# Value bias by a repeating transfer, first input's upper rows on ScalarE, last residual added ahead on GpSimd

**Profiler page.** How to read it: one execution, slowest core, us unless ns; L and a number is a source line. 1 busy time by engine, 2 the same in 40 slices (tenths; PEclk the granted TensorE clock), 3 DMA queues, 4 the chain that set the end, 5 groups by cost and what they waited for, 6 DMA issues and landing times.

```text
span 289.2 us, 7531 instructions; the slowest of 8 cores (288.2 to 289.2 us)
## 1 busy us (share of the span) xinstructions
PE 270.5 (94%) x2796; PEld 188.7 (65%) x2796; DVE 221.8 (77%) x491; ACT 218.0 (75%) x528; POOL 148.0 (51%) x209
## 2 busy tenths in 40 slices
PE   8999998989899998999998999989999899989983
PEld 6665573458755586855686566966558775557982
DVE  1377747987778996799967889877999679977566
ACT  3598846786769977689967799766997759896473
POOL 9500094996037990169930579602799108894000
PEclk9999999999999999999999999999999999999998
DMA  6999500417101748005863028670059100294000
GB/s 165 280 303 294 180 2 0 117 30 169 55 0 43 195 122 223 18 2 129 209 184 107 0 52 216 172 186 1 2 141 222 35 2 0 73 221 116 2 0 18
DMA packets 17894, 31.00 MB, mean 107 GB/s; under 512 B 2881, under 2 KB 4673, under 8 KB 17858
## 3 DMA queue, kind: packets, MB, share of 16 engines
q1 hardware_dynamic: 17712, 30.48, 39.9%
q10 hardware_dynamic: 146, 0.04, 0.1%
HBM read 19.37 MB, written 0.13 MB: 67 GB/s over the span
## 4 chain that ended last, share of the span: by engine, by line
PE 60%; ACT 12%; DVE 12%; POOL 6%; issue 5%; SPq 2%; DMA 1%; DVEq 0%; ACTq 0%; POOLq 0%
PE psT L757 9%; PE psA L742 5%; PE psC L819 4%; PE psB L801 4%; POOL arena L569 4%; PE psB L781 4%; PE psC L757 4%; PE psA L781 3%; PE psC L658 3%; PE psC L751 3%; PE psB L742 2%; PE psA L801 2%; ACT arena L980 2%; PE psA L828 2%; ACT L888 2%
## 5 line engine op out<-in xcount | busy, mean ns | idle before, releaser
L569 POOL TENSOR_TENSOR arena<-arena 128x512 f32<-128x512 f32 x48 | 61.1, 1274 | 74.3 <-DVE arena L1204 74.2
L595 POOL TENSOR_TENSOR arena<-arena,rn 128x512 f32<-128x512 f32 x48 | 49.9, 1043 | 2.4
L757 PE MATMUL psT<-ident,arena 128*128 128x128 f32 x288 | 42.2, 276 | 2.0 <-POOL arena L595 2.0
L757 PEld LDWEIGHTS psT<-ident,arena 128*128 128x128 f32 x288 | 32.3, 141 | 15.7 <-POOL arena L595 6.3
L888 ACT ACT_TABLE_LOAD x25 | 32.1, 1283 | 3.0 <-DVE arena L1063 2.6
L1210 DVE TENSOR_REDUCE n<-arena 128x8 f32<-128x512 f32 x48 | 31.6, 677 | 0.6 <-ACT arena L980 0.5
L997 ACT COPY kT<-psT 64x512 f32<-64x512 f32 x48 | 27.9, 582 | 1.9 <-PE psT L757 1.7
L742 PE MATMUL psA<-wqkv,XS 128*128 128x512 f32 x48 | 25.6, 618 | 1.2 <-DVE XS L1262 0.6
L742 PE MATMUL psB<-wqkv,XS 128*128 128x512 f32 x48 | 25.1, 608 | 0.6 <-DVE arena L1204 0.6
L819 PEld LDWEIGHTS psC<-arena,rest 128*128 128x128 f32 x192 | 23.2, 192 | 2.6 <-issue 2.6
L751 PE MATMUL psC<-wqkv,XS 128*128 128x512 f32 x48 | 24.5, 593 | 0.0
(11 more groups left out here) (131 smaller groups left out, 611.5 us busy)
## 6 DMA issues: line engine op xcount, KB each, us to landing
wqkv<-wqkv_dram SPq DMA_DIRECT2D x36, 256.0 KB, 5.4
Vw<-arena SPq DMA_DIRECT2D x72, 128.0 KB, 2.4
rest<-rest_dram SPq DMA_DIRECT2D x12, 256.0 KB, 5.1
rest<-rest_dram SPq DMA_DIRECT2D x6, 341.0 KB, 7.4
Vw<-arena SPq DMA_DIRECT2D x24, 64.0 KB, 2.0
rest<-rest_dram SPq DMA_DIRECT2D x6, 192.0 KB, 4.0
scales<-scales_dram SPq DMA_DIRECT2D x1, 768.0 KB, 12.6
arena<-vw_dram SPq DMA_DIRECT2D x2, 256.0 KB, 6.9
```

Source lines behind the costliest of these rows:

```text
L569: nc.gpsimd.tensor_tensor(qs[t][j], qs[t][j], qc[t][j % 2], ALU.add).then_inc(added[t], 1)
L595: nc.gpsimd.tensor_tensor(heads(qs[t][j]), heads(qs[t][j]), rn[t][:, HALF_HEADS * j:HALF_HEADS * j + HALF_HEADS].unsqueeze(2) .to_broadcas ...
L757: mm = nc.tensor.transpose(bank[:, 128 * c:128 * c + 128], source[:, 128 * c:128 * c + 128], ident[:, :])
```

**Timings so far.**

- median of 3 runs: 292.55 us (292.15 to 292.8)
- the profiled execution: its own time, and its span: 291.0 us, 289.2 us
- spans of the 8 cores: 288.2 to 289.2 us
- granted TensorE clock: 0.995 to 0.999
- busy: PE, DVE, ACT, POOL: 94%, 77%, 75%, 51%
- chain that ended last: PE 60%, ACT 12%, DVE 12%, POOL 6%

**Computes.**

```python
x = L0_attn_x                                    # (8, 256, 128) float32
# attention, 16 heads of 64; softmax over the QUERY axis
v = einsum('bsd,hpd->bhsp', x, v_w) + v_b        # q, k alike
attn = softmax(scores, axis=2); out = concat @ l_w.T + l_b
x = layernorm(x + out)
x0 = x                                           # (name added here)
for i in range(6):                               # windowed attention, then a gated layer
    x = attn_layer(shift_tokens(x), ...) + x
    x = ffn_layer(shift_tokens(x), ...) + x      # ... @ W2 + b2
x = layernorm(x0 + x)
# shift_tokens: the upper 64 features are taken from the token before
```

**Modification.**

1. The value bias is brought to all 128 partitions by one transfer that repeats the row (4 KB in memory, 512 KB written), on SyncE's queue between the third and the fourth part of the query and key weights. The ones-matrix matmuls, their ScalarE stores, the clearing of the row and the waits for them are gone.
2. The upper rows of XS[0] are copied by ScalarE, the lower ones by VectorE; TensorE waits for both.
3. XR[5] + XS[0] is computed by GpSimd into XS[6]; VectorE's last step adds W2's product and b2 to that and writes y itself.
4. The first half of the value projection no longer waits for XS, which the projections before it have waited for.

```diff
-        vb_row = cT1[:, 0:INNER // TOKENS, :].rearrange("p c t -> p (c t)")
...
             load_qkw(2)
+            sp.dma_start(vb, d["vb"].partition_broadcast(PARTS)).then_inc(vb_in, 16)
             load_qkw(3)
...
+            def last_sum(t):
+
+                for k in reversed(range(t + 1)):
+                    pool.wait_ge(ln_in[k], LAYERS + 1)
+                for dst, a, b in zip(halves(XS, LAYERS, t), halves(XR, LAYERS - 1, t), halves(XS, 0, t)):
+                    last = nc.gpsimd.tensor_tensor(dst, a, b, ALU.add)
+                last.then_inc(last_ready[t], 1)
...
             over_beats(beat, lambda t, s: None)
+            for t in LAST_TILES:
+                last_sum(t)
...
-            def spread_vb(h):
-                pe.wait_ge(vb_in, 16)
-                nc.tensor.matmul(psAB[1][h][:, :], warm[:, :], vb_row[:, HALF * h:HALF * h + HALF], start=True, stop=True).then_inc(vb_spread, 1)
...
-                if s == 1:
-                    pe.wait_ge(vb_stored, 2)
...
             project1(0)
-            spread_vb(0)
             project1(1)
             values1(0)
-            spread_vb(1)
...
                     for k in reversed(range(t + 1)):
+                        if l == 0:
+                            pe.wait_ge(upper_ready[k], 1)
                         pe.wait_ge(xs_ready[k], l + 1)
...
             def project_v(l, t, h):
-                if h == 0:
-                    for k in range(t + 1):
-                        pe.wait_ge(xs_ready[k], l + 1)
-                else:
+                if h == 1:
                     pe.wait_ge(v_stored[t], 2 * l + 1)
...
-            def store_vb(h):
-                act.wait_ge(vb_spread, h + 1)
-                nc.scalar.copy(vb[:, HALF * h:HALF * h + HALF], psAB[1][h][:, :]).then_inc(vb_stored, 1)
...
-            act.wait_ge(vb_cleared, 1)
-            nc.scalar.dma_start(vb_row[0:1, :], d["vb"].unsqueeze(0)).then_inc(vb_in, 16)
...
-            store_vb(0)
-            store_vb(1)
...
             for t in range(TILES):
                 square_dev(0, t)
 
+            def first_upper_x(t):
+                act.wait_ge(xn_turned[t], 1)
+                nc.scalar.mul(halves(XS, 0, t)[1], psC[t][64:128, 256:384], 1.0 / DEV_MULTIPLE).then_inc(upper_ready[t], 1)
+
+            for t in range(TILES):
+                first_upper_x(t)
...
-            nc.vector.memset(vb_row, 0.0).then_inc(vb_cleared, 1)
...
             def store_v1(w):
-                if w % 2 == 0:
-                    dve.wait_ge(vb_stored, w // 2 + 1)
                 dve.wait_ge(v1_done, w + 1)
+                if w == 0:
+                    dve.wait_ge(vb_in, 16)
...
-                lower, upper = halves(XS, 0, t)
-                nc.vector.tensor_scalar(lower, psC[t][0:64, 256:384], 1.0 / DEV_MULTIPLE, None, ALU.mult)
-                nc.vector.tensor_scalar(upper, psC[t][64:128, 256:384], 1.0 / DEV_MULTIPLE, None, ALU.mult).then_inc(xs_ready[t], 1)
+                nc.vector.tensor_scalar(halves(XS, 0, t)[0], psC[t][0:64, 256:384], 1.0 / DEV_MULTIPLE, None, ALU.mult).then_inc(xs_ready[t], 1)
...
             def next_x(l, t):
                 dve.wait_ge(w2_done[t], l + 1)
-                for dst, x, rows in zip(halves(XS, l + 1, t), halves(XR, l, t), (slice(0, 64), slice(64, 128))):
-                    last = nc.vector.scalar_tensor_tensor(out=dst, in0=psT[t][rows, 0:128], scalar=cols[rows, B2 + l:B2 + l + 1], in1=x, op0=ALU.add, op1=ALU.add)
-                last.then_inc(xs_ready[t], 1)
+                rows, sources, targets, done = (slice(0, 64), slice(64, 128)), halves(XR, l, t), halves(XS, l + 1, t), xs_ready[t]
+                if l == LAYERS - 1:
+                    dve.wait_ge(last_ready[t], 1)
+                    sources, targets, done = halves(XS, LAYERS, t), (y[t][0:64, :], y[t][64:128, :]), ln_in[t]
+                for r, x, dst in zip(rows, sources, targets):
+                    last = nc.vector.scalar_tensor_tensor(out=dst, in0=psT[t][r, 0:128], scalar=cols[r, B2 + l:B2 + l + 1], in1=x, op0=ALU.add, op1=ALU.add)
+                last.then_inc(done, 1)
...
             def last_beats(t, s):
-                if s == LAST_SUM[t]:
-                    dve.wait_ge(xs_ready[t], LAYERS + 1)
-                    for rows, a, b in zip((slice(0, 64), slice(64, 128)), halves(XS, LAYERS, t), halves(XS, 0, t)):
-                        last = nc.vector.tensor_tensor(y[t][rows, :], a, b, ALU.add)
-                    last.then_inc(ln_in[t], 1)
```

More of the change, by code:

```diff
@@ L213 @@
 LAST_NORMAL = (8374, 12139)
-LAST_SUM = (2495, 5254)
+LAST_TILES = (1, 0)
 GUARD = (
@@ L415, in postln_kernel @@
         proj1, v1_done, qk1_stored, v1_stored = sem("proj1"), sem("v1_done"), sem("qk1_stored"), sem("v1_stored")
-        vb_cleared, vb_spread, vb_stored = sem("vb_cleared"), sem("vb_spread"), sem("vb_stored")
         score1, max1, exp1, recip1, vs1 = sem("score1"), sem("max1"), sem("exp1"), sem("recip1"), sem("vs1")
         pv1, ctx1, wl_done = sem("pv1"), sem("ctx1"), sem("wl_done")
+        upper_ready, last_ready = sems("upper_ready"), sems("last_ready")
         xs_ready, proj_done, projv_done, v_stored = sems("xs_ready"), sems("proj_done"), sems("projv_done"), sems("v_stored")
```

**After the run.** Change in run time: -0.47%.

The changed kernel takes 291.11 us, the kernel before 292.55 us (medians of 21 runs each). The ratio is 0.9953 with a 95% interval of 0.9935 to 0.9971: 1.4 us faster, where 2.7 us were forecast.

What follows compares the result with a forecast made beforehand. The prediction took TensorE to bound the first attention layer and VectorE the end. It summed 1.72 - 0.2 + 0.2 + 1.0 = 2.7 us of gain to forecast 289.8 us, range 288.8 to 291.1 us.

Steps and rivals of the forecast that it cites:

- Two bias matmuls gone: First attention layer: removing both bias matmuls from TensorE's back-to-back chain was to save 2 x 0.86 = 1.72 us.
- What takes the first bias matmul's place is slowed as it was: Start of TensorE's first attention layer: the first bias matmul's 1.18 us counts only as 0.86 us, its successor being slowed too.
- The transfer costs 0.2 us: First attention layer: the 512 KB bias transfer makes bias and last query and key weights tight; 0.2 us taken off.
- Upper rows of the first input on ScalarE: First inputs: projection starts some 0.35 us earlier, but ScalarE's table load then stands behind the copies; 0.2 us remains.
- The sums taken out of the end: End: second tile's centring starts 1.2 us earlier, ScalarE's work on the first tile takes back 0.2 us; gain 1.0 us.
- The other side: First attention layer: repeating transfer at half rate, bias and weights 3 to 4 us late, 293.3 us; chance of slower 0.04.

**Why the prediction was right in its direction and wrong in its size.**

**The main cause.** The change made the kernel 1.4 us faster (ratio 0.9953, 0.9935 to 0.9971), not the forecast 2.7 us. All of what follows the first scores of the first attention stage became 0.9 us shorter, 278.2 us and not 279.1 us, on seven of the eight cores of the profiled execution; 1.2 us were forecast. Some 0.5 us is left for the start of the first scores, where 1.5 us were forecast, 1.7 us earlier less 0.2 us. With the two bias matmuls gone TensorE runs into loads of weights that have not landed. The latest cores wait longest and also run the matmuls around the wait at half rate, and the slowest core is the time. In the mean over all cores of three executions (two of the changed kernel, one of it without some idle matmuls at the very end) the first scores start at 8.8 us, 0.7 us earlier than the 9.6 us before, and not 1.7 us. With idle matmuls of the same length in the place of the bias matmuls they came back to 9.6 us; with the two waits taken away (the matmuls reading weights that had landed) they came to 8.1 us, and to 7.8 us without the bias transfer too, so that nearly all of the 1.7 us is there once nothing is waited for. In the changed kernel's profile two cores start at 11.6 and 12.1 us, later than any before (10.0 us). That profile is one of the slower executions and the one before a fast one; by the estimate from the medians of 21 runs, less the 1.8 us between time and slowest span and less 279.1 or 278.2 us, the slowest core's first scores start near 11.7 us before and near 11.1 us after.

What the bias part by itself gave the slowest core is not shown. With the old bias put back alone the slowest span had a median of 288.6 us, with the changed kernel 289.1 us, but the two were not measured side by side.

**Two bias matmuls gone, 2 x 0.86 us saved, since TensorE runs back to back: this is the step that failed.** They were on TensorE's chain, and the best core got more than their 1.72 us back (first scores at 7.5 us against 9.6 us in the median before). But the prediction took the busy chain for proof that nothing else was close behind. It checked the last query and key weights and the bias, and neither the second part of those weights nor the first value weights. In the kernel before these landed at 4.9 to 6.7 us and at 6.8 to 7.6 us (issued at 1.6 and 2.1 us, 3.3 to 5.1 and 4.7 to 5.5 us to landing), and their matmuls started at 6.5 us or later and 7.4 us or later. The change wants them at 5.6 and 6.5 us. The trace before said so ahead of time: on core 3 the weight load of the second projection had waited 0.8 us for that transfer while the bias matmul ran. Without the 512 KB transfer first scores at 7.7 to 8.5 us were what 15 of 16 cores reached.

**What takes the first bias matmul's place is slowed as it was, so the slow start costs nothing new: this failed too.** In the kernel before TensorE's matmuls were at full rate from about 7.3 us at the latest. In the changed kernel the slowest core (6) runs the matmuls after its waits at half rate: 2.07 us where 1.03 us is usual. Slow matmuls make 2.4 us of the 4.1 us by which its scores start after those of the fastest core. Two cores, in two executions, show it in the granted clock as well, at 0.50 (1.2 GHz of 2.4 GHz) after TensorE had been idle for 2.5 us. The Trainium skill, on its page "TensorE: Matmul & The Clock Gate", part 1 on the clock gate, says that the throttled state is the default and that activity releases it. The rows of those two cores agree; on the others the matmuls take double time while the record has the clock at 1.00, so there the rate is read from the matmuls' durations. Half rate does not follow every wait: of the 18 cores that waited between the first and the second projection, 4 ran on at half rate. Nor does it need that wait: with the two waits taken away, the core whose first weights came latest still took 1.91 us for its second projection.

**The transfer costs 0.2 us, as bias and last weights come just in time.** Nearly right for the last weights: in two executions one core each waited 0.2 us for them, and no other core did. The bias was waited for on two cores of one execution of the changed kernel, 0.9 and 1.4 us, where it took 7.5 and 8.7 us to land; these cores needed 0.4 us more. In the experiments that kept the transfer it was waited for on seven more cores, up to 1.7 us. What the transfer does to the loads issued ahead of it stays open. Counting cores on which the second weights or the first value weights took 6.3 us or more to land: 6 of 40 with the transfer, 1 of 40 without. So few cores are a hint and no proof that it makes the late case likelier, and it isn't needed for it: without the transfer one core still started its scores at 10.6 us after a wait of 0.43 us. The Trainium skill's page "DMA: Bandwidth & Descriptors", section "Latency and other measured facts", gives an access to HBM 0.2 us on average and 2 us at high load. Here the same 128 KB load took between 3.2 and 7.0 us to land, on eight cores that all start loading at once. That is the time of a whole load and not of one access; the spread goes the same way and is larger, and no run shows what makes it.

**Upper rows of the first input on ScalarE give 0.2 us, as the table load follows.** As measured: 0.3 us earlier for the first projection, 0.1 us back.

**The sums taken out of the end give 1.0 us.** It was 0.6 us (from VectorE's last additions to the last normalisation 4.19 us and not 4.81 us). The path was right, and ScalarE's work on the first tile was counted. Left out were the idle matmuls that TensorE runs ahead of the last centring: 0.89 us, hidden before behind the first sum and now in front of the first tile's centring. Without them the stretch took 3.70 us, a gain of 1.1 us over the kernel before, near the forecast.

**The other side: a late bias and late weights, 293.3 us.** It named the right kind of event and the wrong loads. Single executions came near it or past it (292.85 us, and once 294.29 us, among the 21), the median did not.

**What to carry to other kernels.**

Before work is taken off a busy engine, list every wait that it covered, with its landing time: an engine without idle time can still be one short step ahead of its loads, and what the cut gives is at most the smaller of the work removed and the slack of the next load. On several cores the spread of the landings counts, not their median, since the slowest core is the time. And look for deliberate idle work near the cut: it was sized for the old gap, and may now be the longest thing in it.

**What the hardware showed that was not expected.**

- A load of the same 128 KB, issued at 1.6 us on every core, landed between 4.8 us and 8.6 us over the profiles; in the changed kernel's profile two cores lay about 2 us behind the mean of the rest.
- A short wait on TensorE in the first 8 us can cost several times its length. Without the transfer core 5 waited 0.43 us between the first and the second projection and started its scores 2.4 us after its neighbours, with matmuls at 2.04, 2.07 and 1.85 us. Core 2 of the changed kernel waited 1.73 us at the same place, ran its next projection in 1.13 us and started its scores at 8.9 us. The two differ in the projection ahead of the wait, 2.04 us on the first and 1.11 us on the second. On all eight cores that had run it in 1.25 us or less, the matmuls after the wait were at full rate.
- A transfer that reads 4 KB and writes them to 128 partitions (512 KB) took 5.6 to 8.9 us to land on a busy queue, about as long as the 512 KB of weights behind it (7.0 to 10.0 us).
